# Two neighbouring loads swapped at the head of a queue, and the statistics of three row tiles reordered on VectorE

## The chip, the cores and the metric

The kernel runs on all 8 cores of one Trainium2 chip, as one program in which no core talks to another. The time is that of the slowest core, in microseconds (us). Before the change it is 294.37 us, the median of three runs (294.06 to 295.74).

## The reference, cut to what matters

Two residual layers on x of 2048 x 512, with a dense 2048 x 2048 matrix adj:

```python
h = maximum(layernorm(x), 0)              # (x - mean) / sqrt(var + 1e-5), over the 512 columns
x = x + (adj @ (h @ weight) + bias)       # layer 1
h = maximum(layernorm(x), 0)
A = (adj + adj.T) * 0.5 + eye             # layer 2
dinv = where(A.sum(1) > 0, A.sum(1) ** -0.5, 0)
x = x + (1e-8 * adj) @ (dinv[:, None] * A * dinv[None, :]) @ h
```

Layer 2's first factor is adj again, and the reference multiplies it as Coefficient2 (here adj itself is passed for it): y = (adj @ normalised A) @ h.

## The kernel before, in words

Every core computes layer 1 for all rows and columns, and layer 2 for its own 64 of the 512 columns. Rows of x are cut into 16 tiles of 128; a "block" is 512 rows of the result (4 of them), and a "group" is a stretch of adj transposed that holds two of the 16 tiles of the sum for one block (8 groups a block). The kernel multiplies adj by h first and then by the weight.

For precision each operand is split in two: a_hi and a_lo for adj, h_hi and h_lo for h. A product then takes three matmuls (L373, L374, L375 in `three`). ScalarE makes the upper part (L529 for adj, L541 for h), VectorE the lower (L653, L697). Only the very first group is done otherwise: "step 0", block 0 and group 0, multiplies the unsplit numbers (L388), sixteen matmuls, eight for tile 0 with the first half of the group and eight for tile 1 with the second half. Each eight wait for their half's landing (`first_in[k]`) and for the scaled tile (`plain_ready`). Step 1 uses tiles 2 and 3 and is the first that waits for a_lo (L653) and h_lo (L697).

h of a tile comes from a chain across two engines. VectorE: statistics (`bn_stats`, L657), aggregate (L663), negated mean (L669). ScalarE: square root of the variance (L570), and meanwhile max(x - mean, 0) (L535). VectorE: a reciprocal and a step of refinement, `end_rstd` (L679, L684, L690, L692), which gives 1/sigma. ScalarE: the scaled tile (L578 for tiles 0 and 1, L541 for the others). The four instructions of `end_rstd` depend each on the one before. The function can take the statistics of other tiles in between: its argument `between` names one or two tiles, the first of which is put behind the reciprocal and waits for `x_in[i + 1]`.

Work units of this chain are listed in `HEAD`: tile 0, tile 1, and then pairs (2, 3), (4, 5) and so on. Tiles 2 and 3 come in two separate transfers (`x_in[2]`, `x3_in`), later pairs in one. `stats` has two buffers, one for even and one for odd tiles.

All loads are issued by SyncE on one queue, in the order in which its block of code is written. At the start nothing blocks it: tiles of x, the two halves of group 0, group 1, the pair (4, 5), group 2, the pair (6, 7). Group 3 then waits until step 0 has been done (`step_done(0)`), and each later group for the split of an earlier one. Each engine runs its instructions in the order of its own block; semaphores order the engines among each other. Before step 0 TensorE runs 32 small matmuls on the identity (`WARM_UP`, L438), each of which stands in the trace as two.

Of the kernel before, what the change touches and what calls it, by code (L numbers as in the profile page):

```python
# [30 lines left out]
HEAD = [(0, 1), (1, 2)] + [(t, t + 2) for t in range(2, NT, 2)]  # L31
# [25 lines left out]
def build_program():  # L57
# [69 lines left out]
    with nc.psum_tensor("acc", [P, 8, 512], FP32) as acc, nc.Block() as block:  # L127
# [11 lines left out]
        x_in = [sem(f"x_in{i}") for i in range(len(HEAD))]  # L139
# [84 lines left out]
        def _(sp):  # L224
# [28 lines left out]
            def load_x_tile(t, landed):  # L253
                sp.dma_start(xb[:, t, :], x_tiles[t, :, :]).then_inc(landed, 16)  # L254

            def load_first(k):
                cols = slice(k * BW, (k + 1) * BW)
                sp.dma_start(a_raw[:, 0, cols], adj_t[0, 0, :, cols]).then_inc(first_in[k], 16)

            load_x_tile(0, x_in[0])  # L260
            load_x_tile(1, x_in[1])
            load_first(0)
            load_x_tile(2, x_in[2])
            load_x_tile(3, x3_in)
            load_first(1)
# [374 lines left out]
        def _(dve):  # L640
            steps = [0]

            def noted(ins):
                steps[0] += 1
                ins.then_inc(chain, 1)
                return steps[0]
# [9 lines left out]
            def bn_stats(t):  # L656
                return noted(nc.vector.bn_stats(stats[:, t % 2, :], xb[:, t, :]))  # L657

            def end_stats(i, bn):
                c0, c1 = HEAD[i]  # L660
                dve.wait_ge(chain, bn)
                for t in range(c0, c1):
                    ins = nc.vector.bn_aggr(mv[:, t, :], stats[:, t % 2, :])  # L663
                    if t == c1 - 1:
                        ins.then_inc(var_ready, 1)
                    else:
                        noted(ins)
                dve.wait_ge(var_ready, i + 1)
                nc.vector.tensor_scalar(neg_mean[:, c0:c1], mv[:, c0:c1, 0], -1.0, None, ALU.mult)\  # L669
                  .then_inc(mean_ready, 1)  # L670

            def end_rstd(i, between=None, fill=None):


                c0, c1 = HEAD[i]
                v, r, a, m = mv[:, c0:c1, 1], rt[:, 2, c0:c1], rt[:, 3, c0:c1], rt[:, 4, c0:c1]
                bn = 0
                dve.wait_ge(root_ready, i + 1)
                n = noted(nc.vector.reciprocal(r, rt[:, 1, c0:c1]))  # L679
                if between:  # L680
                    dve.wait_ge(x_in[i + 1], 16)
                    bn = bn_stats(between[0])
                dve.wait_ge(chain, n)
                n = noted(nc.vector.scalar_tensor_tensor(a, r, -0.5, r, ALU.mult, ALU.mult))  # L684
                if between and between[1] > between[0] + 1:
                    bn = bn_stats(between[0] + 1)
                if fill:
                    fill()
                dve.wait_ge(chain, n)
                n = noted(nc.vector.scalar_tensor_tensor(m, v, EPS, a, ALU.add, ALU.mult))  # L690
                dve.wait_ge(chain, n)
                nc.vector.scalar_tensor_tensor(rstd[:, c0:c1], m, 1.5, r, ALU.add, ALU.mult).then_inc(rstd_ready, 1)  # L692
                return bn
# [45 lines left out]
            nc.vector.memset(gscale[:, 0:1], 1.0).then_inc(table_fed, 1)  # L739
            dve.wait_ge(x_in[0], 16)  # L740
            end_stats(0, bn_stats(0))
            end_stats(1, end_rstd(0, HEAD[1]))
            end_rstd(1)
            dve.wait_ge(x_in[2], 16)
            bn_stats(2)
            dve.wait_ge(x3_in, 16)
            end_stats(2, bn_stats(3))

# [197 lines left out]
```

## Time and profile before

| what | us |
|---|---|
| median of three runs | 294.37 |
| the profiled execution, whole | 294.42 |
| its slowest core's span (core 2) | 292.8 |
| the other cores' spans | 291.9 to 292.5 |
| TensorE matmul busy (core 2) | 286.8, 98% |
| VectorE busy | 164.5, 56% |
| ScalarE busy | 74.1, 25% |

The span runs from the first to the last instruction of a core. A busy share is an average over stages: it tells that TensorE has nearly no gap, and not what ends the few that it has. The granted clock of TensorE is 1.00 of full speed on core 2. For the head of the kernel, which is some 17 us long, the rows in order of time tell more than the shares.

### The profile page before, as it was taken

The numbers are of one execution on the slowest core, as the hardware profiler recorded it, in microseconds if no ns is written. First come the engines' busy times: TensorE is split into PE (matmuls) and PEld (weight loads), VectorE is DVE, ScalarE is ACT, GpSimd is POOL, SyncE is SP. The second block draws the span as 40 slices with busy tenths as digits, with TensorE's granted clock in tenths as the row PEclk, the third lists the DMA queues.
The fourth block names the chain that finished last, engine by engine and source line by source line (L and its number), as shares of the span: only waits on it lengthen the run. The fifth ranks groups of instructions, "written<-read, shape, count | busy, mean of one in ns | idle before, by whom it ended". The sixth has DMA issues, their size and how long they took to land.

```text
span 292.8 us, 4345 instructions; the slowest of 8 cores (291.9 to 292.8 us)
## 1 busy us (share of the span) xinstructions
PE 286.8 (98%) x1400; PEld 208.4 (71%) x1400; DVE 164.5 (56%) x358; ACT 74.1 (25%) x112; POOL 15.8 (5%) x18
## 2 busy tenths in 40 slices
PE   7899999999999999999999999999999999999995
PEld 7478788888875867888678588888588887343453
DVE  3598999999681455688303827786416756310100
ACT  3667886501121122102202123011112120100101
POOL 0000000000006000000006000000024000000000
PEclk9999999999999999999999999999999999999999
DMA  5959999999965997781279899519999999990001
GB/s 119 346 156 297 347 247 344 333 297 326 323 197 149 291 348 207 267 260 50 96 197 290 285 258 288 166 49 291 322 320 326 330 329 322 337 316 30 20 18 38
DMA packets 23158, 69.76 MB, mean 238 GB/s; under 512 B 2272, under 2 KB 5472, under 8 KB 23136
## 3 DMA queue, kind: packets, MB, share of 16 engines
q1 hardware_dynamic: 23136, 69.48, 75.9%
q8 instruction: 12, 0.20, 0.3%
q14 instruction: 10, 0.08, 0.2%
HBM read 68.94 MB, written 0.52 MB: 237 GB/s over the span
## 4 chain that ended last, share of the span: by engine, by line
PE 90%; DMA 5%; DVE 2%; issue 1%; SPq 0%; ACT 0%; DVEq 0%; ACTq 0%
PE acc L373 23%; PE acc L374 22%; PE acc L375 22%; PE acc L429 10%; PE acc L485 9%; PE acc L388 2%; DMA a_raw<-adj_t 2%; DMA xb<-x 2%; PE acc L460 1%; DVE h_lo L697 1%; DVE a_lo L653 0%; SPq L254 0%; DVE stats L657 0%; ACT h_hi L541 0%; DVE mv L663 0%
## 5 line engine op out<-in xcount | busy, mean ns | idle before, releaser
L373 PE MATMUL acc<-a_hi,h_hi 128*128 128x512 f32 x248 | 97.6, 394 | 0.2 <-DVE h_lo L697 0.2
L374 PE MATMUL acc<-a_lo,h_hi 128*128 128x512 f32 x248 | 96.7, 390 | 0.0
L375 PE MATMUL acc<-a_hi,h_lo 128*128 128x512 f32 x248 | 96.6, 390 | 0.0
L373 PEld LDWEIGHTS acc<-a_hi,h_hi 128*128 128x128 f32 x248 | 46.6, 188 | 14.5 <-issue 5.2
L653 DVE TENSOR_TENSOR a_lo<-a_raw,a_hi 128x1024 fp32r<-128x1024 f32 x27 | 33.9, 1255 | 36.2 <-ACT a_hi L529 36.2
L375 PEld LDWEIGHTS acc<-a_hi,h_lo 128*128 128x128 f32 x248 | 46.6, 188 | 9.7
L374 PEld LDWEIGHTS acc<-a_lo,h_hi 128*128 128x128 f32 x248 | 46.6, 188 | 9.5
L529 ACT CAST a_hi<-a_raw 128x1024 fp32r<-128x1024 f32 x27 | 28.1, 1046 | 80.2 <-PE acc L375 80.0
L729 DVE SCALAR_TENSOR_TENSOR sum_raw<-sum_raw,tr_raw 128x1024 f32<-128x1024 f32 x27 | 32.5, 1222 | 6.3 <-DMA tr_raw<-adj_t_rows 5.0
L429 PE MATMUL acc<-sum_raw,xb 128*64 128x512 f32 x108 | 27.4, 598 | 0.0
L367 POOL TENSOR_TENSOR xb<-xb,bias_sb 128x512 f32<-128x512 f32 x12 | 15.1, 1288 | 206.2 <-DVE a_lo L653 206.2
L373 PE MATMUL acc<-w_hi,t_hi 128*128 128x512 f32 x64 | 24.9, 390 | 0.0
L374 PE MATMUL acc<-w_lo,t_hi 128*128 128x512 f32 x64 | 24.9, 389 | 0.0
L375 PE MATMUL acc<-w_hi,t_lo 128*128 128x512 f32 x64 | 24.9, 389 | 0.0
L485 PE MATMUL acc<-late,xb 128*64 128x512 f32 (+1 forms) x124 | 23.9, 524 | 0.0
L429 PEld LDWEIGHTS acc<-sum_raw,xb 128*64 128x64 f32 x108 | 8.0, 136 | 15.8 <-issue 15.8
L485 PEld LDWEIGHTS acc<-late,xb 128*64 128x64 f32 x124 | 8.6, 137 | 11.8 <-issue 10.8
L925 DVE TENSOR_TENSOR late<-acc,xb 128x256 f32<-128x256 f32 (+1 forms) x5 | 1.9, 371 | 26.3 <-PE acc L460 26.3
L788 DVE TENSOR_TENSOR t_lo<-acc,t_hi 128x512 fp32r<-128x512 f32 x16 | 11.0, 690 | 8.7 <-ACT t_hi L552 8.5
L375 PEld LDWEIGHTS acc<-w_hi,t_lo 128*128 128x128 f32 x64 | 12.0, 188 | 2.5
L374 PEld LDWEIGHTS acc<-w_lo,t_hi 128*128 128x128 f32 x64 | 12.0, 188 | 2.5
L373 PEld LDWEIGHTS acc<-w_hi,t_hi 128*128 128x128 f32 x64 | 12.0, 188 | 2.5
(76 smaller groups left out, 195.9 us busy)
## 6 DMA issues: line engine op xcount, KB each, us to landing
tr_raw<-adj_t_rows SPq DMA_DIRECT2D x31, 512.0 KB, 9.1
a_raw<-adj_t SPq DMA_DIRECT2D x27, 512.0 KB, 7.5
sum_raw<-adj SPq DMA_DIRECT2D x27, 512.0 KB, 10.2
late<-adj_t SPq DMA_DIRECT2D x26, 512.0 KB, 13.0
xb<-x SPq DMA_DIRECT2D x6, 512.0 KB, 9.4
xb<-adj SPq DMA_DIRECT2D x5, 512.0 KB, 9.0
tr_raw<-adj_t SPq DMA_DIRECT2D x3, 512.0 KB, 9.0
xb<-x SPq DMA_DIRECT2D x4, 256.0 KB, 5.0
```

The source lines that it names most:

```text
L367: nc.gpsimd.tensor_tensor(xb[:, t, :], xb[:, t, :], bias_sb[:, :], ALU.add)\
L373: nc.tensor.matmul(dst, wh, mh, start=first, stop=False)
L374: nc.tensor.matmul(dst, wh, ml, start=False, stop=False)
L375: return nc.tensor.matmul(dst, wl, mh, start=False, stop=last)
L388: return nc.tensor.matmul(acc[:, bank(b, c), :], h_plain[:, k, m], a_raw[:, 0, n], start=t == 0, stop=False)
L429: ins = nc.tensor.matmul(dst, g_own[:, t, :], mov, start=t == 0, stop=t == NT - 1)
L460: ins = nc.tensor.matmul(acc[half:half + OWN, to, i * n:(i + 1) * n], of[:, i, half:half + OWN], by, start=True, stop=True)
L485: ins = nc.tensor.matmul(acc[OWN * k:OWN * (k + 1), to, cols], z_own[:, GK * g + k, :], view[:, k * BW + cols.start:k * BW + cols.stop], s ...
L529: nc.scalar.copy(a_hi[:, s % 2, :], view).then_inc(a_hi_ready, 1)
L653: nc.vector.tensor_tensor(a_lo[:, s % 2, :], raw_slot(s)[0], a_hi[:, s % 2, :].bitcast(FP32), ALU.subtract).then_inc(a_lo_ready, 1)
L729: nc.vector.scalar_tensor_tensor(both, both, 1.0, sum_half(t, h, view), ALU.mult, ALU.add, accum_out=rowsum[:, t, h:h + 1])\
L788: nc.vector.tensor_tensor(t_lo[:, c, :], acc[:, bank(b, c), :], t_hi[:, c, :].bitcast(FP32), ALU.subtract)\
```

## The change

Two places. On the queue, the transfer of group 0's first half is issued ahead of that of x's tile 1. On VectorE, `end_rstd(0)` no longer has tile 1's statistics inside; they come after it, once tile 1 has landed, and `end_rstd(1, (2, 3))` now has tile 2's statistics inside, with the wait for tile 2's landing.

```diff
             load_x_tile(0, x_in[0])
+            load_first(0)
             load_x_tile(1, x_in[1])
-            load_first(0)
             load_x_tile(2, x_in[2])
             load_x_tile(3, x3_in)
             load_first(1)
...
             dve.wait_ge(x_in[0], 16)
             end_stats(0, bn_stats(0))
-            end_stats(1, end_rstd(0, HEAD[1]))
-            end_rstd(1)
-            dve.wait_ge(x_in[2], 16)
-            bn_stats(2)
+            end_rstd(0)
+            dve.wait_ge(x_in[1], 16)
+            end_stats(1, bn_stats(1))
+            end_rstd(1, (2, 3))
             dve.wait_ge(x3_in, 16)
             end_stats(2, bn_stats(3))
```

On SyncE's queue the program of before begins so:

```order
L254 DMA xb<-x 128x512 x2
L258 DMA a_raw<-adj_t 128x512
L254 DMA xb<-x 128x512 x2
L258 DMA a_raw<-adj_t 128x512
L231 DMA a_raw<-adj_t 128x1024
```

and that of after so:

```order
L254 DMA xb<-x 128x512
L258 DMA a_raw<-adj_t 128x512
L254 DMA xb<-x 128x512 x3
L258 DMA a_raw<-adj_t 128x512
L231 DMA a_raw<-adj_t 128x1024
```

The first row of x2 was tiles 0 and 1; now tile 1 stands behind the half group, with tiles 2 and 3.

On VectorE the statistics and 1/sigma of tiles 0 to 3 stand in this order before (`stats<-xb` are a tile's statistics, the pair `x2` is tiles 2 and 3):

```order
L657 BN_STATS stats<-xb 128x6
L663 BN_AGGR mv<-stats 128x2
L669 TENSOR_SCALAR neg_mean<-mv 128x1
L679 RECIPROCAL rt<-rt 128x1
L657 BN_STATS stats<-xb 128x6
L684 SCALAR_TENSOR_TENSOR rt<-rt 128x1
L690 SCALAR_TENSOR_TENSOR rt<-mv,rt 128x1
L692 SCALAR_TENSOR_TENSOR rstd<-rt 128x1
L663 BN_AGGR mv<-stats 128x2
L669 TENSOR_SCALAR neg_mean<-mv 128x1
L679 RECIPROCAL rt<-rt 128x1
```

and after, from tile 0's reciprocal to tile 3's statistics:

```order
L679 RECIPROCAL rt<-rt 128x1
L684 SCALAR_TENSOR_TENSOR rt<-rt 128x1
L690 SCALAR_TENSOR_TENSOR rt<-mv,rt 128x1
L692 SCALAR_TENSOR_TENSOR rstd<-rt 128x1
L657 BN_STATS stats<-xb 128x6
L663 BN_AGGR mv<-stats 128x2
L669 TENSOR_SCALAR neg_mean<-mv 128x1
L679 RECIPROCAL rt<-rt 128x1
L657 BN_STATS stats<-xb 128x6
L684 SCALAR_TENSOR_TENSOR rt<-rt 128x1
L690 SCALAR_TENSOR_TENSOR rt<-mv,rt 128x1
L692 SCALAR_TENSOR_TENSOR rstd<-rt 128x1
```

Tile 1's statistics have moved behind tile 0's last step, and tile 2's from behind tile 1's last step to inside its chain. ScalarE's and TensorE's orders are the same as before.

## Rows read from the trace of the kernel before

**Rows 1.** Spans of the cores, us, and the mean granted TensorE clock.

```profile
core 2: 292.8 us, clock 1.000
core 7: 291.9 us, clock 0.998
```

**Rows 2.** Landings (last number: us from issue) and DMA rate (last column), core 2.

```profile
xb<-x SPq DMA_DIRECT2D x1, 256.0 KB, 2.9
a_raw<-adj_t SPq DMA_DIRECT2D x1, 256.0 KB, 7.0
...
xb<-x SPq DMA_DIRECT2D x1, 512.0 KB, 6.9
...
3.00:4.00 1.00, 1.00 (x12) 1.00 (x12) 0.05 (x1) 0.00 (x0) 0.00 (x0) 1.00 0.95 354
...
5.00:6.00 1.00, 1.00 (x13) 1.00 (x12) 0.74 (x3) 0.98 (x2) 0.00 (x0) 1.00 0.34 14
```

**Rows 3.** In order of time, core 2: start us, duration us, instruction; queue, VectorE, ScalarE.

```profile
1.06 0.86 SPq L254 DMA_DIRECT2D xb<-x  x2
...
1.98 0.42 SPq L258 DMA_DIRECT2D a_raw<-adj_t  x1
...
3.95 0.69 DVE L657 BATCH_NORM_STATS2 stats<-xb 128x6 f32<-128x512 f32 x1 [2.72 <-DMA xb<-x]
...
4.74 0.18 DVE L663 BATCH_NORM_AGGREGATE mv<-stats 128x2 f32<-128x6 f32 x1
...
5.41 0.16 DVE L679 RECIPROCAL rt<-rt 128x1 f32<-128x1 f32 x1 [0.23 <-ACT rt L570]
5.51 0.69 DVE L657 BATCH_NORM_STATS2 stats<-xb 128x6 f32<-128x512 f32 x1
...
6.12 0.14 DVE L684 SCALAR_TENSOR_TENSOR rt<-rt 128x1 f32<-128x1 f32 x1
...
6.63 0.16 DVE L692 SCALAR_TENSOR_TENSOR rstd<-rt 128x1 f32<-128x1 f32 x1
...
6.89 0.72 ACT L578 ACTIVATE sum_raw<-sum_raw,rstd 128x512 f32<-128x512 f32 x1 [0.89 <-DVE rstd L692]
...
7.90 0.16 DVE L679 RECIPROCAL rt<-rt 128x1 f32<-128x1 f32 x1 [0.72 <-ACT rt L570]
...
8.70 0.16 DVE L692 SCALAR_TENSOR_TENSOR rstd<-rt 128x1 f32<-128x1 f32 x1
...
9.54 0.69 DVE L657 BATCH_NORM_STATS2 stats<-xb 128x6 f32<-128x512 f32 x1 [0.68 <-DMA xb<-x]
...
10.63 0.70 DVE L657 BATCH_NORM_STATS2 stats<-xb 128x6 f32<-128x512 f32 x1 [0.40 <-DMA xb<-x]
```

**Rows 4.** The same view of core 2: TensorE, and what releases it.

```profile
1.90 6.34 PE L438 MATMUL acc<-identity 128*64 128x64 f32 x64 [1.90 <-POOL identity L360]
...
9.18 7.11 PE L388 MATMUL acc<-a_raw,sum_raw 128*128 128x512 f32 x16 [0.94 <-DMA a_raw<-adj_t]
...
14.95 0.75 DVE L697 SCALAR_TENSOR_TENSOR h_lo<-sum_raw,rstd,h_hi 128x512 fp32r<-128x512 f32 x1
...
15.84 0.67 PE L373 MATMUL acc<-a_hi,h_hi 128*128 128x512 f32 x1
...
16.38 0.33 SPq L231 DMA_DIRECT2D a_raw<-adj_t  x1
...
23.71 0.70 DVE L657 BATCH_NORM_STATS2 stats<-xb 128x6 f32<-128x512 f32 x1 [0.18 <-DMA xb<-x]
...
32.09 0.39 PE L374 MATMUL acc<-a_lo,h_hi 128*128 128x512 f32 x1
32.32 0.39 PE L375 MATMUL acc<-a_hi,h_lo 128*128 128x512 f32 x1
32.86 0.47 PE L373 MATMUL acc<-a_hi,h_hi 128*128 128x512 f32 x1 [0.15 <-DVE h_lo L697]
```

**Rows 5.** The same view of core 7: the first matmul of step 1.

```profile
15.17 0.47 PE L373 MATMUL acc<-a_hi,h_hi 128*128 128x512 f32 x1
```

## The prediction, made before the changed kernel had run

> **What bounds the kernel now.** I read the spans of the cores first, then the first 25 us of the slowest core in order of time, then the landings of its first transfers, then the place where TensorE next stands still. The profiled execution took 294.42 us, its slowest core spans 292.8 us [rows 1], so 1.62 us lie outside the span; the median of the runs shown is 294.37 us, 0.05 us less, and I treat the two as equal. The page gives TensorE 98% busy, and the change touches only the first 17 us. So the question is how late the unbroken stream of layer 1 starts, and whether a shift of that start reaches the end.
>
> It does reach the end, by the spread between cores: core 2 starts step 1's first matmul (L373) at 15.84 and spans 292.8; core 7 starts it at 15.17 and spans 291.9 [rows 1, 4, 5]. The start differs by 0.67 us and the span by 0.9. A delay of step 1 is therefore priced one for one, less what slack I find further on.
>
> What sets step 1's start? TensorE has three conditions there: step 0's sixteen matmuls issued, a_lo of group 1, h_lo of tile 2. Step 0 starts at 9.18, after 0.94 us of waiting for group 0's first half; the last of its sixteen is out just before 15.84. But h_lo of tile 2 starts at 14.95 and takes 0.75, so it is there at 15.70 [rows 4]. Both conditions are met within 0.15 us of each other. An earlier start of step 0 alone gains next to nothing: TensorE would only stand longer in front of step 1. And h_lo of tile 2 goes back along a chain to tile 3's statistics, which start at 10.63 when x's tile 3 lands [rows 3]. From that start to the end of h_lo is 5.07 us of dependent work of VectorE and ScalarE, which the change leaves alone.
>
> **The change part by part.** (a) *The queue.* Group 0's first half moves from third to second place, x's tile 1 from second to third; nothing else moves, SP issues the same transfers in the same time (0.43 us each for these), and tile 2, tile 3 and all that follows stand behind the same bytes. The trace tells what third place costs. Tile 1, issued at 1.5 (the second of two issued from 1.06 in 0.86 us [rows 3]), takes 2.9 us and lands at 4.4; the third transfer, issued at 1.98, takes 7.0 us and lands at about 8.95 [rows 2]. Between them the transfers nearly stop: 354 GB/s from 3 to 4 us, 14 GB/s from 5 to 6 us, with three more transfers issued and waiting [rows 2]. The pause comes again when the queue starts anew after step 0: the pair of x tiles that is issued behind group 3 takes 6.9 us for its 512 KB [rows 2]. So I read it as something that befalls whatever stands in that place and not as a property of the block of adj_t. Bounds for tile 1's landing: 5.15 us from below (4.4 and 256 KB at 354 GB/s, if there is no pause for it), 9.5 us from above (where the transfer behind group 0's half, tile 2, lands now, since DVE takes it at 9.54 [rows 3]). I take 8.95, the row of the third transfer itself.
>
> By the Trainium skill, page DMA: Bandwidth & Descriptors, section Anatomy of one DMA, a transfer costs about 2.0 us plus its bytes over 436 GB/s (stated for transfers issued from GpSimd), and transfers in one queue flow on; that would land tile 1 near 5.0 us. The first two transfers agree with it (2.9 us against 2.6), the third does not (7.0 us against the same 2.6). By that page the sum would be that of rival B below, by the trace it is that of the forecast.
>
> (b) *Tile 0's chain alone.* In the kernel before, tile 1's statistics (5.51, 0.69 us) stand between the reciprocal (5.41) and the next step (6.12), and 1/sigma of tile 0 starts at 6.63 [rows 3]. Undisturbed, as tile 1's chain runs now, reciprocal to last step is 8.70 - 7.90 = 0.80 us [rows 3]; so tile 0's starts at 6.21, 0.42 us earlier, and the scaled tile is ready at 6.21 + 0.26 + 0.72 = 7.19 (6.89 less 6.63 is the 0.26) [rows 3]. That gain is hidden: the 64 warm-up instructions of TensorE last until 1.90 + 6.34 = 8.24 [rows 4], and the chain was done at 7.61 even before.
>
> (c) *Tile 1's chain, with tile 2's statistics inside.* VectorE now waits for tile 1 until s = 8.95 + 0.05 = 9.00 (its statistics start up to 0.1 after a landing). Behind this wait on the engine stand tile 2's and tile 3's statistics, and with them everything up to step 1. From s, by tile 0's rows of before: aggregate at s + 0.79 (4.74 - 3.95), reciprocal at s + 1.46 (5.41 - 3.95), tile 2's statistics at s + 1.56 (5.51 - 3.95), next step at s + 2.17 (6.12 - 3.95), 1/sigma at s + 2.68 (6.63 - 3.95) [rows 3]. That is 11.68. Tile 2 landed long before 10.56, so its wait costs nothing. Tile 3's statistics follow 0.11 us later, at 11.79, against 10.63: **1.16 us later**. In the kernel before, tile 1's chain ran in VectorE's idle time before tile 2 landed; now it runs after. That is the whole price. The instruction count is the same.
>
> (d) *TensorE's step 0.* Its first eight matmuls start at 8.24 at the earliest (if group 0's half lands at 4.4, now in second place) and about 9.0 at the latest. Sixteen take 15.84 - 9.18 = 6.66 or a little more as pipelined (7.11), so eight take about 3.5 us: they are out at 11.8 or 12.5. The second eight need tile 1 scaled: 11.68 + 0.26 + 0.72 = 12.66. They end in issue at 16.2. This is earlier than h_lo of tile 2, now 15.70 + 1.16 = 16.86, so step 1 starts at 16.86 + 0.14 = 17.0: 1.16 us later. Step 0 as such finishes within 0.2 us of where it did, and so the queue, which waits for it before group 3 (SP at 16.38 [rows 4]), is hardly later.
>
> (e) *What is given back later.* VectorE is dense from 13.8 to 23.7 us and then waits 0.18 us for the next pair of x tiles [rows 4]. That pair is hardly delayed by (d), so the 0.18 is absorbed and VectorE is 0.98 late from there. TensorE next stands still at 32.86, 0.15 us idle, for h_lo of tile 8 [rows 4]: its stream, 0.23 us from one start to the next (32.09 to 32.32), would have gone on at 32.55. With the shift the stream would be ready at 32.55 + 1.16 = 33.71 and h_lo's successor at 32.86 + 0.98 = 33.84. TensorE goes on at the later one, 0.98 later than now. Behind it I find no wait of TensorE for a load; all that follows is its own stream or is released by it. Bounds of the pass-through: 0.98 of 1.16, and, by the cores of rows 1, the full 1.16.
>
> Sum: 294.42 + 0.98 = 295.40 us in the profiled execution's frame, 295.35 in the median's; I predict **295.3 us**, 0.3% slower, which is inside the 0.5% that a measurement of this kernel can tell from no change.
>
> **The rivals.**
>
> *B, tile 1 lands early.* The pause belongs to adj_t's block or to what follows it, and tile 1 lands at 5.15, with tile 2 and 3 as now. Then tile 1's statistics wait only for tile 0's chain, start at 6.32, its reciprocal is at 7.78, and tile 2's wait inside the chain decides: 9.54, next step 10.15, 1/sigma 10.66, tile 3's statistics 10.77, 0.14 us later than now, which the 0.18 us of (e) can cover. Time 294.4. This is also the case in which nothing is slower. For it: the pause has been seen only behind a block of adj_t. Against it: group 0's half stands ahead of tile 1 on the same queue, and then what was slow for the one is likely in front of the other.
>
> *C, tile 1 lands still later.* If group 0's block is slow in itself and lands at 8.95 even in second place, tile 1 follows it as tile 2 does now, at about 9.5. s = 9.55, tile 3's statistics at 12.34, 1.71 us late, 1.53 after the 0.18: 295.9 us. It crosses the 0.5% (295.84) exactly when tile 1 lands after 9.45 us. For it: 14 GB/s while only group 0's block was under way at the head. Against it: that block would then start 0.5 us earlier too.
>
> *D, the whole start of the queue is quicker.* With the block of adj_t asked for 0.47 us earlier the pause ends that much earlier, tile 1 lands at 8.5, and the delay is 1.16 - 0.47 - 0.18 = 0.5 us: 294.9. At the far end the pause disappears, tile 3 lands by 7, its statistics start at 9.12, and TensorE, from 8.24 on without a stop, reaches step 1 at 14.9 to 15.2, 0.65 to 0.9 us earlier: 293.6. Even that is not 0.5%.
>
> **How the numbers follow.** Forecast 0.60; B 0.13; C 0.15; D 0.09, a third of it at its far end; 0.03 for what I do not see. The forecast's own range is 294.9 to 295.8 (pass-through 0.98 or 1.16, landing 0.3 us to either side). Range 294.3 to 296.0: it takes in B, most of C and D's near end. Slower by over 0.5%, over 295.84: two thirds of C, 0.10, and the forecast's upper tail, 0.09, together 0.19. Faster by over 0.5%, under 292.9: only from what I do not see and a lucky far end of D, 0.03. Within 0.5%: 0.78.
>
> **What would show it.** In the changed kernel's trace of the slowest core: VectorE idle from about 6.4 until 9.0 for x's tile 1 (step a; an end at 6.3 means B, 9.5 means C); 1/sigma of tile 0 at 6.2; tile 3's statistics at 11.8 with no wait for a landing before them (step c); a gap of TensorE of up to 0.9 us inside step 0 and one of 0.6 to 0.8 us before step 1, whose first L373 is at 17.0 (d); the wait of 0.18 us near 24 gone, and TensorE at 33.8 where it was at 32.86 (e). The forecast is wrong if step 1 starts before 16.5, or if it starts at 17 and the spans grow by less than 0.7 us.

## The result and the profile after

The changed kernel takes 295.63 us in the median, against 294.83 us of the kernel before in the same comparison. The ratio is **1.0026, 95% interval 1.0015 to 1.0036**: slower by 0.26%, clear of zero and inside 0.5%. 295.3 us had been predicted. Between comparisons the medians of the kernel before differ (294.4 to 295.3 us), so ratios are what is used below.

The spans of the changed kernel, us, with the mean granted TensorE clock (they answer to [rows 1]):

```profile
core 2: 293.4 us, clock 1.000
core 3: 293.6 us, clock 1.000
core 4: 293.7 us, clock 1.000
core 5: 291.9 us, clock 1.000
...
core 7: 291.8 us, clock 1.000
```

Six cores are at 292.8 or more and two at 291.8 and 291.9. The time is that of the slowest core. The head of core 4 in order of time (start us, duration us, instruction, in brackets the idle time before it and what ended it); it answers to [rows 3, 4]:

```profile
1.07 0.39 SPq L254 DMA_DIRECT2D xb<-x  x1
...
1.51 0.42 SPq L258 DMA_DIRECT2D a_raw<-adj_t  x1
...
1.98 1.37 SPq L254 DMA_DIRECT2D xb<-x  x3
...
6.17 0.16 DVE L692 SCALAR_TENSOR_TENSOR rstd<-rt 128x1 f32<-128x1 f32 x1
...
7.45 3.67 PE L388 MATMUL acc<-a_raw,sum_raw 128*128 128x512 f32 x8
8.65 0.69 DVE L657 BATCH_NORM_STATS2 stats<-xb 128x6 f32<-128x512 f32 x1 [2.32 <-DMA xb<-x]
...
10.22 0.69 DVE L657 BATCH_NORM_STATS2 stats<-xb 128x6 f32<-128x512 f32 x1
...
11.34 0.16 DVE L692 SCALAR_TENSOR_TENSOR rstd<-rt 128x1 f32<-128x1 f32 x1
11.45 0.69 DVE L657 BATCH_NORM_STATS2 stats<-xb 128x6 f32<-128x512 f32 x1
...
12.46 3.67 PE L388 MATMUL acc<-a_raw,sum_raw 128*128 128x512 f32 x8 [1.34 <-ACT sum_raw L578]
...
16.65 0.47 PE L373 MATMUL acc<-a_hi,h_hi 128*128 128x512 f32 x1 [0.52 <-DVE h_lo L697]
```

What to see. VectorE is through with tile 0 at 6.3 us and then stands 2.32 us for x's tile 1. Tile 2's and tile 3's statistics follow at once, with no wait for a landing: both have long landed. Tile 3's start at 11.45, where core 2 of before had 10.63. TensorE starts earlier than before, at 7.45, but gains nothing: it stands 1.34 us in the middle of step 0 for tile 1's scaled form and 0.52 us ahead of step 1, whose first matmul is at 16.65 instead of 15.84. (The rows count double here, as in the warm-up: the x8 rows are four matmuls of the code each, and what is called sixteen matmuls of step 0 are sixteen rows of eight.)

On cores 5 and 7 tile 1 landed early. The landing row of core 7 (the last number is the time from issue to landing, us), and then windows of 1 us of core 4, with the transfer rate in GB/s on the right:

```profile
xb<-x SPq DMA_DIRECT2D x1, 256.0 KB, 5.0
```

```profile
3.00:4.00 1.00, 1.00 (x12) 1.00 (x12) 0.10 (x1) 0.00 (x0) 0.00 (x0) 1.00 1.65 129
4.00:5.00 1.00, 1.00 (x12) 1.00 (x11) 0.79 (x3) 0.03 (x1) 0.00 (x0) 1.00 0.10 2
5.00:6.00 1.00, 1.00 (x16) 1.00 (x15) 0.55 (x4) 0.95 (x2) 0.00 (x0) 1.00 0.71 113
```

Issued at about 2.0, tile 1 was there at 7.0 on core 7, and that core shows no loss: its step 1 starts at 15.10. On core 4 the pause in the transfers lies from 4 to 5 us, 1 us earlier than on core 2 of before [rows 2].

### The profile page after: what moved, and what is told of

It is laid out like the page before. It is cut to its first block, busy times and chain, and to the rows that moved or that the text cites. A ratio compares the mean times of both kernels' runs of the same rounds, so it can differ in the third digit from the quotient of the medians.

```text
span 293.7 us, 4345 instructions; the slowest of 8 cores (291.8 to 293.7 us)
## 1 busy us (share of the span) xinstructions
PE 286.7 (98%) x1400; PEld 207.2 (71%) x1400; DVE 164.1 (56%) x358; ACT 74.3 (25%) x112; POOL 15.8 (5%) x18
## 4 chain that ended last, share of the span: by engine, by line
PE 93%; DMA 2%; DVE 1%; issue 1%; ACT 1%; SPq 0%; DVEq 0%; ACTq 0%
PE acc L373 25%; PE acc L375 24%; PE acc L374 24%; PE acc L429 10%; PE acc L485 9%; DMA xb<-x 2%; PE acc L460 1%; DVE stats L657 1%; ACT a_hi L529 0%; DVE h_lo L697 0%; DVE a_lo L653 0%; ACT rt L570 0%; DVE mv L663 0%; SPq L258 0%; SPq L254 0%
## 5 line engine op out<-in xcount | busy, mean ns | idle before, releaser
L373 PE MATMUL acc<-a_hi,h_hi 128*128 128x512 f32 x248 | 97.3, 392 | 0.8 <-DVE h_lo L697 0.5
L373 PEld LDWEIGHTS acc<-a_hi,h_hi 128*128 128x128 f32 x248 | 46.5, 188 | 16.0 <-issue 6.4
L653 DVE TENSOR_TENSOR a_lo<-a_raw,a_hi 128x1024 fp32r<-128x1024 f32 x27 | 33.9, 1255 | 36.9 <-ACT a_hi L529 36.8
L373 PE MATMUL acc<-w_hi,t_hi 128*128 128x512 f32 x64 | 24.9, 389 | 0.0
L373 PEld LDWEIGHTS acc<-w_hi,t_hi 128*128 128x128 f32 x64 | 12.0, 188 | 2.5
```

Source lines behind the costliest of these rows:

```text
L373: nc.tensor.matmul(dst, wh, mh, start=first, stop=False)
L653: nc.vector.tensor_tensor(a_lo[:, s % 2, :], raw_slot(s)[0], a_hi[:, s % 2, :].bitcast(FP32), ALU.subtract).then_inc(a_lo_ready, 1)
```

## The experiments

Each run's trace gives all eight cores of one execution. The core named is the slowest of that execution, and "step 1" is the start of its first L373 (L376 with the small read, L372 with two queues).

| kernel | ratio, 95% interval | slowest core | step 1, us | its span, us | difference |
|---|---|---|---|---|---|
| before | 1 | 2 | 15.84 | 292.8 | 277.0 |
| changed | 1.0026 (1.0015 to 1.0036) | 4 | 16.65 | 293.7 | 277.1 |
| order only | 0.9997 (0.9975 to 1.0018) | 3 | 16.00 | 293.0 | 277.0 |
| queue only | 1.0115 (1.0065 to 1.0164) | 3 | 19.16 | 297.3 | 278.1 |
| queue only, longer warm-up | 1.0062 (1.0038 to 1.0086) | 5 | 17.86 | 294.8 | 276.9 |
| tile 3's statistics late | 1.0047 (1.0035 to 1.0060) | 5 | 17.50 | 294.2 | 276.7 |
| no wait for tile 1 | 0.9998 (0.9982 to 1.0015) | 7 | 15.83 | 292.8 | 277.0 |
| x's tiles first | 1.0134 (1.0076 to 1.0193) | 0 | 20.91 | 299.5 | 278.6 |
| small read first | 1.0014 (0.9998 to 1.0029) | 3 | 15.99 | 293.9 | 277.9 |
| group 0's half on a second queue | 1.0146 (1.0126 to 1.0166) | 6 | 19.77 | 297.1 | 277.3 |

The last column is the main finding: what follows step 1's first matmul takes 276.7 to 277.3 us in seven of the ten rows, with starts from 15.83 to 19.77. The other three have a further stop of TensorE later in layer 1, always for an h_lo: 0.73 us at 53.68 (queue only), 1.18 us at 55.88 (x's tiles first) and 0.87 us at 28.07 (small read first):

```profile
55.88 0.47 PE L373 MATMUL acc<-a_hi,h_hi 128*128 128x512 f32 x1 [1.18 <-DVE h_lo L697]
```

Over all cores of all ten traces the difference is 276.6 to 277.5 us, but for these three and core 6 of the kernel with x's tiles first (a stop of 0.52 us). So the price of an edit in the head is the shift of that one start on the slowest core, and where a later stop comes on top, its length as well. Neither the kernel before nor the changed one has such a stop of more than 0.15 us.

### The two halves of the change alone

**Order only**: the changed kernel with the queue put back.

```diff
             load_x_tile(0, x_in[0])
-            load_first(0)
             load_x_tile(1, x_in[1])
+            load_first(0)
             load_x_tile(2, x_in[2])
```

> Only VectorE's order is changed; the queue is the old one, so x's tile 1 lands at about 4.4 us. My theory: the order costs nothing to 0.15 us: tile 1's statistics at 6.3, tile 2's inside its chain wait for the landing at 8.8 to 9.5, tile 3's start 1.2 us after them (10.1 to 10.8 against 10.0 to 10.6), step 1 at 15.2 to 15.9; ratio 1.000 (0.999 to 1.001). Rival, the order is the cost: 1.0026 as in the changed kernel, with step 1 at 16.6.

It came out at 0.9997. The slowest core, core 3, in order of time:

```profile
6.77 0.69 DVE L657 BATCH_NORM_STATS2 stats<-xb 128x6 f32<-128x512 f32 x1
8.62 7.11 PE L388 MATMUL acc<-a_raw,sum_raw 128*128 128x512 f32 x16 [0.68 <-DMA a_raw<-adj_t]
9.57 0.69 DVE L657 BATCH_NORM_STATS2 stats<-xb 128x6 f32<-128x512 f32 x1 [1.17 <-DMA xb<-x]
10.79 0.69 DVE L657 BATCH_NORM_STATS2 stats<-xb 128x6 f32<-128x512 f32 x1
```

Tile 1's statistics run at 6.77 in what would be idle time, tile 2's wait for the landing at 9.5, tile 3's follow 1.22 us later. The order by itself costs nothing that this measurement can tell (the interval ends at 1.0018), and no core's step 1 comes later than 16.00. The loss needs the changed queue.

**Queue only**: the kernel before with the two transfers swapped (the change's first hunk alone).

> Only the queue is changed (group 0's first half ahead of x's tile 1); VectorE keeps the old order, in which tile 1's statistics stand inside tile 0's chain. My theory: the price of the change is tile 1's late landing (8.6 us in the changed kernel's trace instead of 4.4), and the new order on VectorE softens it, because the old one also makes tile 0 wait. Then VectorE stands from 5.4 to 8.65 us inside tile 0's chain, 1/sigma of tile 0 starts at 9.8 instead of 6.2, the first eight matmuls at 10.8, tile 1's 1/sigma at 11.3, tile 3's statistics at about 12.1 (11.4 in the changed kernel), the second eight follow without a gap until 17.5, and step 1 starts at 17.6: 1.7 to 2.2 us later than before, time +0.6% (1.006 +- 0.002). Rival: the order on VectorE is what costs, and the queue alone costs nothing: 1.000, step 1 at 15.2 to 15.8.

The direction was right and the size was not: 1.0115, twice what I expected. VectorE behaves as written (on core 3 it stands inside tile 0's chain until 8.79, tile 3's statistics come at 12.7), but step 0 started at 11.03 and took 8.70 us instead of 7.11. Core 3, TensorE in order of time:

```profile
11.03 8.70 PE L388 MATMUL acc<-a_raw,sum_raw 128*128 128x512 f32 x16 [2.71 <-ACT sum_raw L578]
```

and in windows of 1 us (columns: window, length, busy and count of PE, PEld, DVE, ACT, POOL, then the granted TensorE clock, the DMA share, GB/s):

```profile
9.00:10.00 1.00, 0.00 (x0) 0.00 (x0) 0.79 (x4) 0.00 (x0) 0.00 (x0) 1.00 1.00 391
10.00:11.00 1.00, 0.00 (x0) 0.00 (x1) 0.35 (x3) 0.84 (x3) 0.00 (x0) 0.91 1.10 354
11.00:12.00 1.00, 0.97 (x1) 0.49 (x2) 0.52 (x4) 0.68 (x2) 0.00 (x0) 0.50 0.90 307
12.00:13.00 1.00, 1.00 (x3) 0.47 (x2) 1.00 (x3) 0.72 (x1) 0.00 (x0) 0.50 0.94 315
...
14.00:15.00 1.00, 1.00 (x3) 0.41 (x3) 0.49 (x4) 1.00 (x3) 0.00 (x0) 0.88 0.88 326
15.00:16.00 1.00, 1.00 (x4) 0.41 (x3) 0.33 (x2) 1.00 (x2) 0.00 (x0) 1.00 0.79 307
```

TensorE stood 2.71 us ahead of step 0; the granted clock fell to 0.50, the lower of its two levels (1.2 instead of 2.4 GHz), and came back to 1.00 within step 0. Five of the eight cores show it (2, 3, 5, 6, 7). The length of the stop alone does not decide it: core 2 stood 1.85 us and its clock fell, core 4 stood 2.78 us and kept 1.00. In the changed kernel's trace no core's clock falls; the longest stop up to step 0's end is 1.50 us (core 3). Step 1 is held by step 0 in this kernel and no longer by tile 3's statistics: on core 3 h_lo of tile 2 is there at 17.7 and step 1 starts at 19.16. So the changed order on VectorE, which lets TensorE begin at 7.5 us, keeps the kernel from the worst of the changed queue. I had said that it "softens" the queue's price and had not seen by how much.

**The same with a longer warm-up**, to take the clock out of it.

```diff
-WARM_UP = 32
+WARM_UP = 56
```

> The queue-only kernel (1.0115 times before) with 56 instead of 32 warm-up matmuls, so that TensorE works until about 10.9 us instead of 8.3. In the queue-only trace five cores stood 2 us or more ahead of step 0, had a granted clock of 0.50 for 2 to 4 us afterwards and took 8.7 us for step 0's sixteen matmuls instead of 7.1. Theory: 1.7 us of that kernel's loss is this clock, the rest (1.2 to 1.7 us) the late start. Then here all cores have clock 1.00 through step 0, the sixteen take 7.1 us, and the ratio is 1.004 to 1.006. Rival: the longer loss has another cause (loads that queue behind the late step 0): the sixteen take 7.1 us, and yet the ratio stays at 1.009 or more.

1.0062, just above what was expected, and the rival's 1.009 lies above the interval's upper end of 1.0086. The sixteen matmuls take 7.1 us again, and no core's clock falls. The slowest core, core 5:

```profile
9.16 0.72 ACT L578 ACTIVATE sum_raw<-sum_raw,rstd 128x512 f32<-128x512 f32 x1 [2.67 <-DVE rstd L692]
11.29 7.13 PE L388 MATMUL acc<-a_raw,sum_raw 128*128 128x512 f32 x16
17.86 0.79 PE L373 MATMUL acc<-a_hi,h_hi 128*128 128x512 f32 x1
```

The point estimates differ by 1.0115 - 1.0062 = 0.0053, or 1.6 us, and the sixteen matmuls had lost 8.70 - 7.11 = 1.6 us. That the two agree is in part chance. The intervals overlap, and the longer warm-up has a price of its own: tile 0 is scaled at 9.88 here (9.16 + 0.72), but step 0 starts only when the warm-up ends, at 11.29. That the clock cost the sixteen matmuls 1.6 us is shown by the traces of the two kernels, and not by the ratios; what the queue costs without the clock and without the longer warm-up was not measured. The cores of the queue-only kernel that kept their clock (0, 1 and 4) have step 1 at 16.33 to 16.86 and spans of 293.5 to 293.8.

### The wait for tile 1

**Tile 3's statistics late**, everything else as before: the kernel before with tile 2's statistics computed three times.

```diff
             dve.wait_ge(x_in[2], 16)
+            for _ in range(2):
+                dve.wait_ge(chain, bn_stats(2))
             bn_stats(2)
```

> The kernel before, queue and order untouched, with tile 2's statistics computed three times over, each after the last, so that tile 3's statistics start later and nothing else does. My theory: the whole price of the change is this start (11.4 us instead of 10.0 to 10.6), and it goes to the end nearly one for one. Here tile 2 lands at 8.8 to 9.5 and tile 3's statistics start 2.2 us after that, at 11.0 to 11.8; step 1 starts at 16.3 to 17.0, TensorE stands 0.5 us or more ahead of it, step 0 is as before; ratio 1.0025 (1.001 to 1.004), as of the changed kernel. Rival: the loss of the changed kernel comes from the gap inside step 0 or from transfers that queue behind it; then here the ratio is 1.000.

The ratio is 1.0047 [1.0035, 1.0060], above the changed kernel's and above my range. The slowest core, core 5 (the x4 row is tile 2's statistics three times and then tile 3's, which start at 11.90):

```profile
9.22 7.11 PE L388 MATMUL acc<-a_raw,sum_raw 128*128 128x512 f32 x16 [1.00 <-DMA a_raw<-adj_t]
9.70 2.88 DVE L657 BATCH_NORM_STATS2 stats<-xb 128x6 f32<-128x512 f32 x4 [0.90 <-DMA xb<-x]
15.47 1.23 DVE L653 TENSOR_TENSOR a_lo<-a_raw,a_hi 128x1024 fp32r<-128x1024 f32 x1 [1.09 <-ACT a_hi L529]
17.50 0.47 PE L373 MATMUL acc<-a_hi,h_hi 128*128 128x512 f32 x1 [1.17 <-DVE h_lo L697]
```

Step 0 runs there without a gap inside, from 9.22, as in the kernel before (9.18), and yet step 1 is 1.66 us late, after a stop of 1.17 us for tile 2's h_lo. The span grows by 1.4 us. So a late start of tile 3's statistics gives a loss of this kind, with no change of the queue and none inside step 0. Two things make it larger than the change's: the start is 0.45 us later than on core 4 of the changed kernel, and from there to step 1 it is 5.60 us instead of 5.20, since a_lo (L653) starts 0.5 us after ScalarE's a_hi has ended and not 0.1 us. Why it does was not found, so the size of this run says less than its sign.

**No wait for tile 1**: the changed kernel, in which VectorE takes tile 1's statistics of tile 0 and only ScalarE waits for tile 1. It leaves out tile 1's own statistics, so that tile is normalised with tile 0's numbers; the work of the engines is the same.

```diff
-            dve.wait_ge(x_in[1], 16)
-            end_stats(1, bn_stats(1))
+            end_stats(1, noted(nc.vector.bn_stats(stats[:, 1, :], xb[:, 0, :])))
...
                 root_head(t)
+                if t == 1:
+                    act.wait_ge(x_in[1], 16)
                 center(t, t)
```

> The changed kernel, in which VectorE no longer waits for x's tile 1: tile 1's statistics are taken of tile 0 (the same work on other data, so tile 1 is normalised by the wrong numbers); ScalarE alone waits for tile 1's landing before it centres it. Queue and everything else as in the changed kernel. My theory: the wait on VectorE is the price; without it tile 2's statistics wait only for their own landing (8.6 to 9.1), tile 3's start at 10.0 to 10.4, step 1 at 15.1 to 15.7, step 0 starts at 7.5 to 8.5 and its second half follows at 10 to 12 with no gap over 0.3 us; ratio 0.999 (0.998 to 1.000). Rival: what costs is the landing of tile 1 for ScalarE and TensorE (step 0's second half); then step 1 stays at 16.6 and the ratio at 1.0026.

0.9998: the loss is gone. The slowest core, core 7:

```profile
8.21 7.11 PE L388 MATMUL acc<-a_raw,sum_raw 128*128 128x512 f32 x16 [0.53 <-DMA a_raw<-adj_t]
8.76 0.72 ACT L535 ACTIVATE sum_raw<-xb,neg_mean 128x512 f32<-128x512 f32 x1 [0.86 <-DMA xb<-x]
9.40 0.70 DVE L659 BATCH_NORM_STATS2 stats<-xb 128x6 f32<-128x512 f32 x1 [1.23 <-DMA xb<-x]
10.63 0.69 DVE L659 BATCH_NORM_STATS2 stats<-xb 128x6 f32<-128x512 f32 x1
15.83 0.47 PE L373 MATMUL acc<-a_hi,h_hi 128*128 128x512 f32 x1 [0.51 <-DVE h_lo L699]
```

Tile 1 landed as late as in the changed kernel: ScalarE waits 0.86 us for it and takes it at 8.76. VectorE waits only for tile 2, which it takes at 9.40, and tile 3's statistics follow at 10.63, the time of before. Step 0 runs in one piece and 0.97 us earlier than on core 2 of before, but step 1 starts where it did, now behind 0.51 us of waiting for h_lo. Both claims of the prediction are in these rows: the earlier step 0 is worth nothing, since tile 3's statistics hold step 1 (here by way of tile 2's landing); and the wait of VectorE for tile 1 was the price.

### What the pause in the transfers follows

**x's tiles first**: the kernel before, with the first half of group 0 moved behind tile 3, to fifth place.

```diff
             load_x_tile(1, x_in[1])
-            load_first(0)
             load_x_tile(2, x_in[2])
             load_x_tile(3, x3_in)
+            load_first(0)
             load_first(1)
```

> VectorE's order as before; the queue loads x's tiles 0, 1, 2, 3 and then both halves of group 0, which moves the first block of adj_t from third to fifth place. Theory P (the pause in the transfers befalls whatever stands in third place or is under way from 4.5 to 7 us): tile 2 lands at 8.0 to 9.0, tile 3 at 8.6 to 9.6, group 0's first half only at 9.5 to 10.5, step 0 starts there, and step 1 1.0 us later than before: ratio 1.003. Theory K (the pause belongs to the first block read from adj_t): tiles 2 and 3 land by 5.2 and 6.0, their statistics start before 8.9, group 0's first half lands at 8.5 to 9.5: ratio 1.000.

Tile 2, now third, was issued at 2.0 and took 5.4 us on core 0, so it landed at 7.4: the pause is there with nothing but x in the first four places. The windows of core 2 (last column GB/s):

```profile
3.00:4.00 1.00, 1.00 (x12) 1.00 (x12) 0.00 (x0) 0.00 (x0) 0.00 (x0) 1.00 1.04 387
4.00:5.00 1.00, 1.00 (x12) 1.00 (x11) 0.88 (x2) 0.00 (x0) 0.00 (x0) 1.00 1.90 131
5.00:6.00 1.00, 1.00 (x18) 1.00 (x17) 0.66 (x4) 0.90 (x2) 0.00 (x0) 1.00 0.18 68
```

So theory K falls, and with it the reason for rival B. Theory P named the landings roughly right and was early for the last of them: tile 2 landed at 7.0 to 7.9 on seven cores and at 5.6 on core 7, and on seven cores step 0 started at 10.1 to 10.7, on core 0 at 12.0. It missed the time: 1.0134 [1.0076, 1.0193] instead of 1.003. On the two cores that kept their clock, 2 and 7, its price came out: step 1 at 17.08 and 16.84, spans of 293.8 and 293.5. The missing part is the clock, and on core 0 the later landing and the later stop shown above as well. Core 0:

```profile
12.00 9.46 PE L388 MATMUL acc<-a_raw,sum_raw 128*128 128x512 f32 x16 [4.09 <-DMA a_raw<-adj_t]
20.91 0.79 PE L373 MATMUL acc<-a_hi,h_hi 128*128 128x512 f32 x1
```

TensorE stood 4.09 us, its clock was at 0.50 from 10 to 16 us, and the sixteen took 9.46 us.

**A small read of adj_t first**: 512 bytes ahead of everything.

```diff
+            sp.dma_start(tr_raw[0:1, 0, 0:P], adj_t[0, 0, 0:1, 0:P]).then_inc(probed, 16)
             load_x_tile(0, x_in[0])
...
+            sp.wait_ge(probed, 16)
             load_sym(0)
```

> The kernel before with one transfer more, issued first of all: 512 bytes of adj_t's first row into a place that is loaded anew much later (the queue waits for it before layer 2's first loads, where it has long landed). Theory P (the pause in the transfers from about 4.5 to 7.5 us follows time, or what is under way, whatever tensor is read): landings as before plus the 0.4 us of the additional issue, group 0's first half at 8.3 to 9.4, ratio 1.000 to 1.002. Theory K1 (the pause is the first access to adj_t): it is paid at the start and the large transfers flow on, group 0's first half lands by 6 us, x's tile 3 by 7.5, step 1 starts 0.3 to 0.7 us earlier, ratio 0.998.

1.0014 [0.9998, 1.0029], as theory P has it. On core 3 group 0's half, issued at 2.36, took 6.6 us; the rate was 76 GB/s from 5 to 6 us. The first access to adj_t is not the cause. That the ratio lies above 1 at all need not come from the head: the slowest core's step 1 is at 15.99, 0.15 us later than before, and its span has the stop of 0.87 us at 28.07 in it.

**Group 0's half on ScalarE's queue**, the first thing that ScalarE does:

```diff
+            act.dma_start(a_raw[:, 0, 0:BW], adj_t[0, 0, :, 0:BW]).then_inc(first_in[0], 16)
             act.wait_ge(table_fed, 1)
```

> The kernel before, with group 0's first half issued by ScalarE on its own queue at its very start, and no longer by SyncE; x's tiles 0 to 3 follow each other on SyncE's queue. Theory PQ (the pause befalls the third place of a queue): group 0's half, first on its queue, lands by 4.5 to 5 us, x's tile 2 at 7.5 to 8.5, tile 3 at 8.5 to 9.0; step 0 starts at 8.2 or as soon as the warm-up ends, tile 3's statistics 1 us earlier: ratio 0.997 to 0.999, and it would beat both kernels. Theory PT (the pause comes after the first 0.5 to 0.7 MB of the core, from 4.5 to 7 us, whatever the queue): three transfers share the first stretch, one or two of tile 0, tile 1 and group 0's half are late, tile 3 lands as before: ratio 0.999 to 1.003.

1.0146 [1.0126, 1.0166]; neither range held it. Core 6, the first landing of each queue, both issued at about 1.1 (last column: us from issue to landing):

```profile
a_raw<-adj_t ACTq DMA_DIRECT2D x1, 256.0 KB, 6.9
xb<-x SPq DMA_DIRECT2D x1, 256.0 KB, 6.7
```

The half group took 6.9 us though it was first on its own queue, and now tile 0, the first of SyncE's queue, took 6.7 as well, where it had landed by 3.9. The rate does not nearly stop here (184, 143, 129 and 234 GB/s from 3 to 7 us on core 6), but a second queue gains nothing: the two share the early stretch, so that neither of the first transfers is in time. TensorE then stood 4.62 us ahead of step 0 on this core, for tile 0's scaled form, and the sixteen took 8.68 us. Theory PT was right that no queue goes past the slow stretch, and two terms were missing in its cost. The one is tile 0's late landing, which moves all of VectorE's chain: on the three cores that kept their clock (2, 3 and 5) step 1 is at 17.5 to 17.6 and the spans are 294.2 to 294.3. The other is the clock, which fell on the other five.

## Why the prediction was right, point by point

- **What bounds it.** Right for this change. Step 1's first matmul decides, and it is held by tile 3's statistics: on the six late cores of the changed kernel TensorE waits 0.52 us there for h_lo of tile 2. It is no law of this kernel: with the changed queue and the old order on VectorE, step 0 holds it.
- **(a) The queue.** The mechanism was right, the size a little off. Tile 1 in third place landed at about 8.6 on the slowest core, not 8.95 (its statistics start at 8.65, and between 8.09 and 8.78 on the five others that were late). Cores 5 and 7 had it at 7.1 and 7.0, between rival B's 5.15 and rival D's 8.5. The reading that the pause does not belong to adj_t was right, as the run with x first shows. It begins earlier than I took it to: group 0's half, in second place, took 5.7 us on core 4 and 3.1 us on core 1.
- The page's figure for a transfer (Trainium skill, DMA: Bandwidth & Descriptors, Anatomy of one DMA) would have put tile 1 near 5.0, as an estimate; the trace has 7.0 to 8.7 and decides, so the forecast rightly rested on the row.
- **(b) Tile 0 alone.** Right: 1/sigma at 6.17 on core 4 against 6.21 predicted, and without effect.
- **(c) Tile 1's chain.** Right to the hundredth in its steps: from tile 1's statistics to tile 3's are 11.45 - 8.65 = 2.80 us, 2.79 had been worked out. The start was 0.35 us too late, so tile 3's statistics were predicted at 11.79 and came at 11.45.
- **(d) Step 0.** Right in what waits for what, off in the sizes: the gap inside is 1.34 us on core 4 instead of at most 0.9, and the stop ahead of step 1 0.52 us instead of 0.6 to 0.8. The gap is longer since TensorE began at 7.45: the warm-up ended there, earlier than the 8.24 that I had taken as fixed (it ends between 7.3 and 8.6 on the eight cores of this trace). Step 1 at 16.65, not 17.0.
- **(e) What is given back.** This step failed in part. I expected 0.18 us back. On core 2 step 1 is 0.73 us later than before (16.57) and TensorE passes the next stop 0.45 us later (33.31 instead of 32.86), so 0.28 us came back there; but the spans of this core differ by 0.6 us. Between the slowest cores, 4 and 2, nothing came back at all: the start is 0.81 us later and the span 0.9 us longer. The wait of VectorE near 24 us on core 2 is gone, as I had said; its statistics of tile 8 start 0.47 us later than before:

```profile
24.18 0.67 DVE L657 BATCH_NORM_STATS2 stats<-xb 128x6 f32<-128x512 f32 x1
```

- **The sum.** 0.98 us was predicted in the profiled frame; the profiled execution went from 294.42 to 295.37 us, 0.95 us. That this is so close is luck: the delay of step 1 was taken 0.35 us too long (1.16, it is 0.81 between the slowest cores), and the 0.18 us that I took off for what is given back does not show there. Both are one execution each; the ratio of many runs gives 0.0026 x 294.8 = 0.8 us.
- **The rivals.** B and C did not come. On cores 5 and 7 tile 1 landed earlier than D's near end had it and step 1 was not late (15.22 and 15.10); that could not help, since the other six set the time.

## What to carry to other kernels

Before swapping two loads, look up which places of the queue land early and ask who waits behind each: here the load that moved from second to third place was on the path of everything, and the one that moved ahead was needed no earlier than the warm-up's end. Where engine A waits for two things that are ready within 0.15 us of each other, making one earlier gains nothing and making the other later costs in full; the test is to give the late one for free, as in the run without the wait for tile 1. And a stop of TensorE has two prices, its own length and the risk that the matmuls behind it run at half the clock, as they did here behind some stops of 1.85 us and more.

## What the runs showed of the hardware that was not expected

After the first transfers of the program there is a stretch in which the core's transfers nearly stop: the lowest window of 1 us has 14 to 64 GB/s on the eight cores of before and 2 to 55 on those of the changed kernel. It lies between 4 and 6 us, and on before's cores the rate is still 127 to 184 GB/s from 6 to 7. It came with adj_t or x in third place and with a small read ahead. With two queues no window after 3 us is under 107 GB/s, and yet the first transfer of each queue took 5.7 to 6.9 us. What makes the stretch stayed open. TensorE kept its full clock across the stops of 0.94 us before and of up to 1.50 us after the change, and of 1.75 us with tile 3's statistics late. Across longer ones both happened: in the queue-only kernel the clock fell after 1.85 us on core 2 and not after 2.78 us on core 4, and with x first it did not fall after 3.19 us on core 2 and did after 4.09 us on core 0. Where it fell, sixteen matmuls took 8.6 to 9.5 us instead of 7.1. What makes the difference between equal stops was not tried.
